# An attention and expert-routing layer on one core: first products gated by their own tap, clearing transfers moved ahead of the late shared experts, six result buffers, and the first norm's inverse root on VectorE

**Trace summary.** The page is one execution under the profiler, slowest core; times in us unless marked ns, Lnnn a source line. Parts: engine busy times, 40 slices in busy tenths (PEclk is TensorE's granted clock), DMA queues, the critical chain, the costliest instruction groups (busy, mean ns, idle before and its releaser), DMA issues.

```text
span 1202.9 us, 16566 instructions
## 1 busy us (share of the span) xinstructions
PE 819.0 (68%) x4598; PEld 700.2 (58%) x4598; DVE 531.5 (44%) x1902; ACT 261.1 (22%) x627; POOL 561.9 (47%) x574
## 2 busy tenths in 40 slices
PE   4988667676666674652278677776788776777385
PEld 2776556564555554531136677666777765777275
DVE  2478464655546484642124442333333333333165
ACT  2232222121222221120012222222222222222012
POOL 0003545353555555466302565555555555565522
PEclk9888868777778776795589777888878789788589
DMA  6120303131313121012214333323233333331195
GB/s 158 43 71 27 111 32 114 32 111 34 111 42 103 42 79 45 34 50 80 56 32 112 95 88 84 78 74 77 74 87 81 86 81 77 86 83 37 46 411 197
DMA packets 96602, 101.05 MB, mean 84 GB/s; under 512 B 22312, under 2 KB 80414, under 8 KB 96515
## 3 DMA queue, kind: packets, MB, share of 16 engines
q1 hardware_dynamic: 72035, 61.56, 18.7%
q0 software_dynamic: 21504, 36.75, 9.2%
q10 hardware_dynamic: 2976, 1.69, 0.5%
HBM read 56.14 MB, written 45.88 MB: 85 GB/s over the span
## 4 chain that ended last, share of the span: by engine, by line
PE 33%; another core or an unknown queue 26%; issue 17%; DVE 14%; ACT 4%; DMA 4%; ACTq 1%; POOL 1%; DVEq 0%; POOLq 0%; SPq 0%
PE bb L1244 5%; PE fc L1037 3%; PE fa L1037 3%; DMA out<-arena 2%; PE pa L1062 2%; PE fb L1037 2%; PE fb L1267 2%; PE ba L1254 2%; PE pb L1267 2%; PE fc L1267 2%; PE pa L1267 1%; DVE arena L1007 1%; PE bb L1132 1%; DVE arena L983 1%
## 5 line engine op out<-in xcount | busy, mean ns | idle before, releaser
L408 POOL DMA_INDIRECT y_dram<-arena x288 | 281.9, 979 | 270.6 <-ACT arena L557 163.6
L389 POOL DMA_INDIRECT rows_dram<-rows x256 | 256.4, 1002 | 188.5 <-DVE rows L879 113.7
L1244 PE MATMUL bb<-weights,arena 88*128 x768 | 133.3, 337 | 73.0 <-DVE arena L983 34.0
L1244 PEld LDWEIGHTS bb<-weights,arena 88*128 88x128 f32 x768 | 121.7, 245 | 84.5 <-issue 84.5
L1037 PE MATMUL fc<-arena 128*128 128x128 f32 x384 | 64.3, 321 | 65.6 <-ACT arena L469 42.5
L380 POOL TENSOR_TENSOR rstd<-var_eps,minus_half 128x2 f32<-128x2 f32 (+1 forms) x24 | 23.2, 967 | 174.2 <-DVE var_eps L614 150.5
L1037 PEld LDWEIGHTS fc<-arena 128*128 128x128 f32 x384 | 58.6, 228 | 77.2 <-ACT arena L469 54.9
L1037 PE MATMUL fb<-arena 128*128 128x128 f32 x384 | 60.3, 307 | 36.7 <-DVE arena L672 35.8
L983 DVE COPY arena<-ba 88x512 f32<-88x512 f32 x48 | 32.7, 681 | 115.9 <-remote 72.3
L1037 PEld LDWEIGHTS fb<-arena 128*128 128x128 f32 x384 | 55.7, 220 | 44.1 <-issue 37.7
L469 ACT ACTIVATE arena<-fb 128x512 f32<-128x512 f32 x40 | 23.9, 597 | 226.3 <-remote 130.4
(11 more groups left out here) (259 smaller groups left out, 1529.3 us busy)
## 6 DMA issues: line engine op xcount, KB each, us to landing
arena<-y_dram SPq DMA_DIRECT2D x16, 1024.0 KB, 8.7
arena<-rows_dram SPq DMA_DIRECT2D x192, 76.0 KB
weights<-experts SPq DMA_DIRECT2D x16, 608.0 KB
arena<-rows_dram SPq DMA_DIRECT2D x192, 38.0 KB
y_dram<-arena POOLq DMA_INDIRECT x288
rows_dram<-rows POOLq DMA_INDIRECT x256
rows_dram<-zero SPq DMA_DIRECT2D x8, 304.0 KB
xc<-x_chan SPq DMA_DIRECT2D x8, 256.0 KB
```

Source lines behind the costliest of these rows:

```text
L389: pool.indirect_dma_start(rows_dram, bass.IndirectOffsetOnAxis(ap=slot_of(a)[:, i, k:k + 1], axis=0), rows[:, NT * a + i, :], None).then_i ...
L408: pool.indirect_dma_start(y_dram, bass.IndirectOffsetOnAxis(ap=go_to[:, t:t + 1], axis=0), y_sb[q % YRING][:, i, :], None, bounds_check=B ...
L1244: mm = pe.matmul(blk(bb, i), blk(lhs, i)[0:I, :], weights[0:I, bass.ds(at[q][h][i] + 2 * I, D)], start=(h == 0), stop=(h == halves(q) - 1))
```

**Timings so far.**

| what | value |
|---|---|
| median of 3 executions | 1202.58 us (1199.48 to 1203.59) |
| the profiled execution | 1204.69 us, span 1202.9 us |
| TensorE / VectorE / ScalarE / GpSimd busy, share of the span | 68% / 44% / 22% / 47% |
| mean granted TensorE clock | 0.80 of full |
| late shared experts, first to last product | 593.1 to 641.0 us |
| ScalarE's longest wait, ahead of the late shared experts (for their first transposed tile) | 51.8 us |
| VectorE's wait for GpSimd's root in the first norm, all 8 sequences | 4.5 us |
| ScalarE's waits for result stores at the end | 26.4 us in 10 waits |

**Task.**

```python
def _layernorm(x, axis=-1, eps=1e-05):
    m = jnp.mean(x, axis=axis, keepdims=True)
    v = jnp.var(x, axis=axis, keepdims=True)
    return (x - m) / jnp.sqrt(v + eps)

def _attn(x, Wq, Wk, Wv, Wb, conv_q, conv_k, conv_v, g, Wo):      # x (8, 512, 128)
    q, k, v = (silu(causal_conv4(x @ W, c)) for W, c in ((Wq, conv_q), (Wk, conv_k), (Wv, conv_v)))
    q, k = q / norm(q), k / norm(k)                               # by head, 4 heads of 32
    A = einsum('bnihd,bnjhd->bnij', k * beta, k)                  # chunks of 64 tokens
    T = inverse(I + tril(A, -1)); W, U = T @ (k * beta), T @ (v * beta)
    # scan over the 8 chunks with the diagonal of the state, then a norm by head, g and Wo
    return out

def _ffn(x, gate_w, gate_bias, Wg, Wu, Wd, Sg, Su, Sd):
    rw = route(x, gate_w, gate_bias)                              # 8 of 64 experts, weights for a token
    expert_out = vmap(lambda g, u, d: (silu(x @ g.T) * (x @ u.T)) @ d.T)(Wg, Wu, Wd)
    routed = einsum('eth,te->th', expert_out, rw)
    shared = (silu(x @ Sg.T) * (x @ Su.T)) @ Sd.T
    return routed + shared

x = _layernorm(x + _attn(x, ...))
x = _layernorm(x + _ffn(x, ...))
```

**Patch.** Four parts. (1) TensorE's four waits ahead of everything (constants, zeros, bf16 tables, small weights) go to the first instruction that needs each; its first products wait for their own tap alone. (2) ScalarE issues all its 24 clearing transfers before the late shared experts instead of eight there and four after each of four sequences; TensorE transposes the next sequence's tile, and ScalarE copies it, one step earlier than before. (3) The last stage has six result buffers instead of two. (4) The first norm's inverse root is computed on VectorE by a seed and three Newton steps; GpSimd keeps the power for the second norm. Several semaphores are merged to make room, with the same order of work.

```diff
@@ result buffers
-        PAIRS, YIN = B * NT // 2, 8
+        PAIRS, YIN, ROUT = B * NT // 2, 8, 6
-        r2 = [part(2 * D).rearrange("p (i c) -> p i c", i=2) for _ in range(2)]
+        r2 = [part(2 * D).rearrange("p (i c) -> p i c", i=2) for _ in range(ROUT)]
...
-                if u >= 2:
-                    act.wait_ge(out_done[u % 2], 16 * (u // 2))
+                if u >= ROUT:
+                    act.wait_ge(out_done[u % ROUT], 16 * (u // ROUT))
@@ GpSimd
-            for _, a, n in sorted([(a * CYCLE + AT["rstd"], a, -1) for a in range(B)]
-                                  + [(a * CYCLE + at, a, n) for a in range(B) for n, at in enumerate(SPREAD)]):
-                if n < 0:
-                    inverse_std(a)
-                else:
-                    scatter(a, n)
+            for _, a, n in sorted((a * CYCLE + at, a, n) for a in range(B) for n, at in enumerate(SPREAD)):
+                scatter(a, n)
@@ ScalarE
-            def clear(e):
-                at = ends_of(ENG.Activation, e, e + 4)
-                for n in range(4):
-                    act.dma_start(rows_dram[bass.ds(at[n], HALF), :], zero[0:HALF, :]).then_inc(S.zero_pad, 16)
-
             act.wait_ge(S.zero_set, 1)
             act.wait_ge(S.pad_done, 1)
-            clear(SP_PADS)
-            clear(SP_PADS + 4)
+            for e in range(SP_PADS, E, 8):
+                at = ends_of(ENG.Activation, e, e + 8)
+                for n in range(8):
+                    act.dma_start(rows_dram[bass.ds(at[n], HALF), :], zero[0:HALF, :]).then_inc(S.zero_pad, 16)
+            shared(EARLY, "c")
             for s in range(EARLY, B):
-                for op in ("c", "s0", "s1"):
-                    shared(s, op)
-                if s < B - 1:
-                    clear(SP_PADS + 8 + 4 * (s - EARLY))
+                shared(s, "s0")
+                if s + 1 < B:
+                    shared(s + 1, "c")
+                shared(s, "s1")
@@ VectorE
                 if op == "shift":
                     if a >= 2:
                         dve.wait_ge(S.x1_done, a - 1)
-                    shifted(a)
+
+                    dve.wait_ge(S.ve_done, a + 1)
+                    seed(var_eps[n][:, :], half_var[:, :], neg_rstd[:, :], S.lnr_done, 11 * a)
+                    for m in range(3):
+                        newton(half_var[:, :], neg_rstd[:, :], step_var[:, :], S.lnr_done, 11 * a + 2 + 3 * m)
+                    dve.wait_ge(S.lnr_done, 11 * (a + 1))
+                    dve.tensor_scalar(rstd[n][:, :], neg_rstd[:, :], -1.0, None, ALU.mult)
+                    dve.scalar_tensor_tensor(out=shift[n][:, :], in0=mean_var[n][:, :, 0], scalar=1.0,
+                                             in1=neg_rstd[:, :], op0=ALU.mult, op1=ALU.mult).then_inc(S.nmr_done, 1)
@@ TensorE
                 if op == "kt":
+                    if a == 0:
+                        pe.wait_ge(S.consts_in, 16)
...
                 if op == "logits":
+                    if a == 0:
+                        pe.wait_ge(S.small_in, 16 * 9)
...
                 if op == "rank":
+                    if a == 0:
+                        pe.wait_ge(S.zero_set, 1)
+                        pe.wait_ge(S.bf_set, 1)
...
-            pe.wait_ge(S.consts_in, 16)
-            pe.wait_ge(S.zero_set, 1)
-            pe.wait_ge(S.bf_set, 1)
-            pe.wait_ge(S.small_in, 16 * 9)
...
             for s in range(EARLY, B):
-                shared(s, "t")
+                if s == EARLY:
+                    shared(s, "t")
                 shared(s, "g0")
+                if s + 1 < B:
+                    shared(s + 1, "t")
                 if s > EARLY:
                     shared(s - 1, "d")
                 shared(s, "g1")
```

More of the change, by code:

```diff
@@ L86 @@
           o=287, osq=289, rms=292, rnewt0=293, rnewt1=294, rnewt2=296, on=301, to=305, to_c=307, res=295, wo=310,
-          mom=314, rstd=315, shift=319, x1=323, x1t=324, x1t_c=331, logits=334, tanh=342, sc=367, r0=343, r1=344, r2=350,
+          mom=314, shift=319, x1=323, x1t=324, x1t_c=331, logits=334, tanh=342, sc=367, r0=343, r1=344, r2=350,
           r3=352, r4=353, r5=357, r6=362, r7=368, rank=370, r8=377, key0=379, key1=382, key2=385)
@@ L201, in block_program @@
         var_eps, rstd, shift = ([sb(f"{m}{n}", [P, NT]) for n in range(2)] for m in ("var_eps", "rstd", "shift"))
+        half_var, step_var, neg_rstd = sb("half_var", [P, NT]), sb("step_var", [P, NT]), sb("neg_rstd", [P, NT])
         group_sum, group_rank, group_on = sb("group_sum", [P, 32]), sb("group_rank", [P, 32]), sb("group_on", [P, 32], I32)
@@ L218, in block_program @@
             sx_done sd_mm ksd_done osd_done y_done tr_mm u_done o_done osq_done t_done orms_done orr_done on_done
-            ont_mm ont_done res_mm wo_mm st_done mv_done ve_done rstd_done nmr_done x1_done x1t_mm x1t_done
+            ont_mm ont_done res_mm wo_mm st_done ve_done lnr_done rstd_done nmr_done x1_done x1t_mm x1t_done
             logit_mm route_step tanh_done score_done
-            pick_done e24_done w_done ws_done wi_done rw_done ka_done ta_done rank_mm ranked_done
+            pick_done e24_done w_done ws_done rw_done ka_done rank_mm ranked_done
             carry_done kb2_done tb_done low_done meta_done at_done scat04 scat15 scat26 scat3 scat7
             x1s_mm x1s_done sg_mm su_mm ss2_done m_done shy_mm base_done
-            col_mm col_done ntl_done cum_mm cut_done rest_mm cum_done pad_done ge_done wide_done e_mm local_done
+            col_mm col_done ntl_done cum_mm cut_done rest_mm pad_done ge_done wide_done e_mm
             row_done wcol_done id_done zero_pad
-            xq_in0 xq_in1 xq_in2 xq_in3 xt_mm xt_done gu_mm sil_done hid_done own_done both_done at_w_done go_done
+            xq_in0 xq_in1 xq_in2 xq_in3 xt_mm xt_done gu_mm sil_done hid_done both_done at_w_done go_done
             ht_mm ht_done ye_mm ye_done half_zero ys0 ys1 ys2 ys3
-            y4_in0 y4_in1 y4_in2 y4_in3 y4_in4 y4_in5 y4_in6 y4_in7 half_done sum_mm ln2_done out_done0 out_done1""".split()
+            y4_in0 y4_in1 y4_in2 y4_in3 y4_in4 y4_in5 y4_in6 y4_in7 half_done sum_mm ln2_done out_done0 out_done1 out_done2 out_done3 out_done4 out_done5""".split()
         S = type("S", (), {n: sem(n) for n in names})
         xc_in = [S.xc_in0, S.xc_in1]
-        out_done = [S.out_done0, S.out_done1]
+        out_done = [S.out_done0, S.out_done1, S.out_done2, S.out_done3, S.out_done4, S.out_done5]
         xq_in = [S.xq_in0, S.xq_in1, S.xq_in2, S.xq_in3]
@@ L336, in _ @@
                     sp.dma_start(rows_dram[bass.ds(at[n], HALF), :], zero[0:HALF, :]).then_inc(S.zero_pad, 16)
-            sp.wait_ge(S.row_done, 1)
+            sp.wait_ge(S.row_done, 2)
             sp.wait_ge(S.zeros_out, 16 * B)
@@ L369, in _, with inverse_std @@
                 sp.dma_start(out[u // 2, u % 2 * 2 * P:(u % 2 + 1) * 2 * P, :].rearrange("(i p) c -> p i c", p=P),
-                             r2[u % 2]).then_inc(out_done[u % 2], 16)
+                             r2[u % ROUT]).then_inc(out_done[u % ROUT], 16)
                 if u + YIN < PAIRS:
                     load_result(u + YIN)
-            for n in range(2):
-                sp.wait_ge(out_done[n], 16 * (PAIRS // 2))
+            for n in range(ROUT):
+                sp.wait_ge(out_done[n], 16 * len(range(n, PAIRS, ROUT)))
         @block.gpsimd
         def _(pool):
-            def inverse_std(b, tiles=NT):
-                pool.wait_ge(S.ve_done, b + 1)
+            def inverse_std(b, tiles):
+                pool.wait_ge(S.ve_done, B + b + 1)
                 pool.tensor_tensor(rstd[b % 2][:, 0:tiles], var_eps[b % 2][:, 0:tiles], minus_half[:, 0:tiles],
@@ L413, in _ @@
                     pool.wait_ge(S.ln2_done, u - 1)
-                inverse_std(B + u, 2)
+                inverse_std(u, 2)
         @block.scalar
@@ L578, in _ @@
                 act.wait_ge(S.nmr_done, B + u + 1)
-                if u >= 2:
-                    act.wait_ge(out_done[u % 2], 16 * (u // 2))
+                if u >= ROUT:
+                    act.wait_ge(out_done[u % ROUT], 16 * (u // ROUT))
                 for i in range(2):
-                    ins = act.activation(r2[u % 2][:, i, :], blk((pa, pb, fa, fb)[u % 4], i), ACT.Identity,
+                    ins = act.activation(r2[u % ROUT][:, i, :], blk((pa, pb, fa, fb)[u % 4], i), ACT.Identity,
                                          bias=shift[u % 2][:, i:i + 1], scale=rstd[u % 2][:, i:i + 1])
@@ L608, in moments, with shifted @@
                 ins.then_inc(S.st_done, 1)
-                dve.wait_ge(S.st_done, b + 1)
+                dve.wait_ge(S.st_done, 2 * b + 1)
                 for i in range(tiles):
                     ins = dve.bn_aggr(mean_var[n][:, i, :], stats[:, i, :])
-                ins.then_inc(S.mv_done, 1)
-                dve.wait_ge(S.mv_done, b + 1)
+                ins.then_inc(S.st_done, 1)
+                dve.wait_ge(S.st_done, 2 * b + 2)
```

(32 more changed lines are left out.)

**Outcome.** Run time went up by 2.7%.

The changed kernel takes 1234.85 us (1225.78 to 1242.97) against 1203.62 us for the kernel before, a ratio of 1.0267 with a 95% interval of 1.0238 to 1.0296: slower by 31 us, where 18 us less was forecast. The profiled execution took 1236.57 us, its span is 1234.8 us.

The account below looks back on a forecast made before the run. The prediction gave each place its own limit: first waits, TensorE's products in the shared rounds, saturated DMA at the end, VectorE's root. It summed 4 + 12 + 5 - 3 = 18 us gained, about 1185 us, range 1174 to 1196 us.

Parts of the forecast that it names:

- the start: First sequence: TensorE, waiting only for its own tap, starts at about 10 us instead of 14.52 us; 4 us gained.
- the late shared experts: Late shared experts: early clears and a hidden copy leave TensorE's products, 6.5 to 7 us a round; four rounds give 12 us.
- the end: Last stage: six result buffers remove the backlog of stores left when the last load lands; 5 us gained.
- the root on VectorE: First norm: 2.43 us against about 1.2 us via GpSimd, falling in VectorE's gaps; 3 us lost over eight sequences.
- The limit: Last stage: DMA engines saturated until 1185 us, nearly free after, so six buffers cannot bring the results in sooner.
- The opposite side: Root's 2.43 us on the path in all eight sequences, 19 us; smaller shared gain, load-bound end: 1206 us; slower given 0.07.

**Why the prediction was wrong.**

The prediction counted 4 us gained at the start, 12 us in the late shared experts and 5 us at the end, against 3 us lost for the root on VectorE, and came to 1185 us. The kernel took 1234.85 us.

**The main cause.** GpSimd's root of the first norm was not only an operation of about 1 us. GpSimd works in order, and from the second sequence on the root had to wait 4 to 8 us for the variance, in the middle of the 32 scatters that write the previous sequence's rows. With the root gone the 32 scatters run in one piece of 40 us. While they run, TensorE's results reach the other engines late, by up to 15.0 us in the half rows before and by up to 22.4 us in the whole rows after, and the pause that let them catch up is gone. In the traces a sequence grows from 65 to 70 us, the second one by 24 us, and the eighth first norm moves from 520.8 to 579.3 us. With nothing but the wait put back on GpSimd the changed kernel went from slower than the kernel before (ratios 1.0267 and 1.013 in two jobs) to slightly faster (0.9917); with the wait placed ahead of the 32 scatters, so that they stayed in one piece, it went to 1.0633; 29 of its 64 us over the changed kernel's profile beside it come behind the eighth norm, where the last row of scatters starts later. So it is mainly the unbroken piece that costs, not the longer root.

**The step that failed** was "It falls among the inversion's operations of the next sequence, where VectorE has gaps; I count 3 us lost over eight sequences." It priced the operation at its new place and not what leaves its old one. That part alone cost 48 us: 6 to 9 us of it are the longer root (below), and by difference about 40 us are left for the unbroken scatters. The kernel before had two hints, on its page (the shares of the chain that ended last, by engine, and the root's row):

```profile
PE 33%; another core or an unknown queue 26%; issue 17%; DVE 14%; ACT 4%; DMA 4%; ACTq 1%; POOL 1%; DVEq 0%; POOLq 0%; SPq 0%
...
L380 POOL TENSOR_TENSOR rstd<-var_eps,minus_half 128x2 f32<-128x2 f32 (+1 forms) x24 | 23.2, 967 | 174.2 <-DVE var_eps L614 150.5
```

GpSimd idled ahead of the root, waiting for the variance; the timeline gives 131 us of it to the first norm, 83 us ahead of the first one and then 4 to 8 us in each of the other seven. I took idle time of an engine off the path as free. It was time in which the scatters paused. And 26% of the chain was already waiting for "another core or an unknown queue", that is for something that the profile does not name; TensorE's late results appear there.

**The root itself.** The seed and three steps took 2.5 us a sequence, as read beforehand from the other norm. Against the power on GpSimd, with the scatters broken in both, they cost 6 us in all by the ratios (0.9917 and 0.9867) and 8.8 us by the medians; 3 us were forecast. The intervals of the two ratios overlap, so the sign fits and the size was probably too small, which these runs do not settle.

**The start** gained 4.5 us (the first sequence's key copy at 28.54 instead of 33.07 us); forecast 4 us.

**The late shared experts** gained 15.2 us (47.4 to 32.2 us); forecast 12 us. A round fell to 5.7 us, less than the 6.5 to 7 us that I took for TensorE's products: the first product of a round, 1.85 us long behind its idle time, takes 1.02 us without it, at a granted clock of 1.00 (the higher level, 2.4 GHz) where it had been 0.55 (mostly the lower, 1.2 GHz).

**The end** gained 4.0 us; forecast 5 us. The limit was seen rightly: the DMA engines are full for 46 to 47 us after the first load in both kernels, and only what comes behind them shrank.

Undoing the root's move and keeping these three parts gave a ratio of 0.9867, 16 to 19 us less than the kernel before, close to their forecast sum of 21 us. The move alone gave 1.0388, 48 us more. The opposite side that the prediction named, all of the root's 2.43 us on the path in each sequence, reached 1206 us and was not the mechanism either.

**What stays open** is why scatters from GpSimd make TensorE's results late. It is not the bulk loads: with them moved out of the scatters' time VectorE still had a wait of 25.90 us that ended 4 us after the piece. In a held stretch of 28 us, in the run with the wait ahead of the scatters, the DMA engines were 17% busy, with the scatters' packets only, so DMA bandwidth does not show there as the limit. Waiting for instructions does not show either: no packet of an instruction queue falls into that stretch or into the 14 us behind it, in which the engines went on. The Trainium skill ("Runtime: NRT & Kernel Launch", section Instruction fetch mechanics) says that an engine's instructions come in blocks of 16 KiB by DMA, mostly hidden. The trace of the changed kernel agrees in one instruction queue (41 packets, 0.67 MB) and has packets of about 8 KiB in the other (47, 0.39 MB).

**What to carry to other kernels.**

Before an instruction leaves an engine's queue, ask what its wait did for the others: an idle gap on an engine off the path can pace the traffic that this engine starts. When a wait is taken out of a queue of transfers, put a bare wait at its place as the first experiment; it separates the pacing from the operation in one run. Where scatters run beside a latency-bound chain, look for results that reach the next engine late while the scatters run, and at once when they pause.

**What the runs showed of the hardware.**

- While GpSimd issued a row of scatters, TensorE's results reached the other engines late, later as the row went on. In one row of 40 us the product of 374.75 us was taken up by ScalarE at 395.89 us, and that of 379.54 us by VectorE at 411.32 us, 5 us after the row's last scatter was issued. TensorE, idle meanwhile, was granted 0.56 of its clock there, that is its lower level of 1.2 GHz most of the time.
- It is TensorE's signals alone: in the attention stages of the kernels before and after, 86 of its 199 recorded signals in rows of scatters came over 2 us late, and none of VectorE's or ScalarE's. The kernel before paid it too, in its half rows.
- TensorE's rows in the timeline do not show the delay: a product stands at its early time with its usual length. The trace's record of the semaphore of the product of 379.54 us stands at 411.30 us, just ahead of VectorE's start; whether the product or only the signal came late, no run here shows.
- The price of such rows differs between jobs: the same two kernels stood at ratios of 1.0267 and 1.013.
